# A state-space stack with mixture of experts: where ScalarE's first scaled tiles of each half are written

## What was changed

In each half, ScalarE now scales both outer tiles (j = 0 and j = 3) of the first state and writes them into `acc` itself, where they start the sums; VectorE starts only j = 1 and j = 2 with a plain multiplication. ScalarE takes no tile of the second state: VectorE adds all four. So the first pair of a half uses no `prod` buffer, the second pair is the one into which the later ones are summed, and GpSimd has six pair additions and a join a half where it had seven and a join. The buffers rotate accordingly.

```diff
-V_BUFFER = (0, 1, 2, 1, 2, 1, 2, 1, 2, 1, 0, 1, 0, 1, 0, 1)
+V_BUFFER = (None, 0, 1, 2, 1, 2, 1, 2, None, 1, 2, 0, 2, 0, 2, 0)
 def by_act(tile):
-    return tile[0] == "state" and tile[2] == V_AT[tile[1] % 2]
+    what, k, j = tile
+    if what == "state" and k % STATES < 2:
+        return k % STATES == 0 and j in V_AT
+    return what == "state" and j == V_AT[k % 2]
...
-    return ("join", pair // HALF_Q) if pair % HALF_Q == 0 else ("pair", pair), old < 0
+    return ("join", pair // HALF_Q) if pair % HALF_Q == 1 else ("pair", pair), old < 0
...
-        mine = [(4 * q + V_SUM_AT[q], ("pair", q))] if q % HALF_Q else []
+        mine = [(4 * q + V_SUM_AT[q], ("pair", q))] if q % HALF_Q > 1 else []
...
-            emptied, in_last = emptied_before(q)
-            if k % 2 == 0 and not (kind.first and in_last):
...
-            act.activation(prod[:, V_BUFFER[q], k % 2, :], turn[:, BANK[tile], :], ACT.Copy,
-                           scale=c_now[:, j, n:n + 1]).then_inc(v_done, 1)
+            hf, begins = q // HALF_Q, q % HALF_Q == 0
+            if begins and j == 0 and not kind.first:
+                old = "y", hf, HB - 1
+                behind = TURN_TILES if hf == 0 else 0
+                act.wait_ge(turn_full, turn_base(G, kind) + (ALL_TURNS.index[old] + 1 - behind))
+            if k % 2 == 0 and not begins:
+                emptied, in_last = emptied_before(q)
...
+            out = acc[:, hf, j, :] if begins else prod[:, V_BUFFER[q], k % 2, :]
+            act.activation(out, turn[:, BANK[tile], :], ACT.Copy, scale=c_now[:, j, n:n + 1]).then_inc(v_done, 1)
...
-            total = prod[:, V_BUFFER[q - q % HALF_Q]]
+            total = prod[:, V_BUFFER[q - q % HALF_Q + 1]]
...
-            pool.tensor_tensor(both, both, prod[:, V_BUFFER[hf * HALF_Q]], ALU.add).then_inc(vsum_set, 1)
+            pool.tensor_tensor(both, both, prod[:, V_BUFFER[hf * HALF_Q + 1]], ALU.add).then_inc(vsum_set, 1)
...
+            begun = "state", hf * STATES, j
             first, before = False, ("state", k - 1 - by_act(("state", k - 1, j)), j)
-            if before[1] < hf * STATES:
+            if before[1] < hf * STATES and by_act(begun):
+                dve.wait_ge(v_done, act_base(G, kind) + (kind.turns.by_act[begun] + 1 + C_PROD))
+            elif before[1] < hf * STATES:
```

More of the change, by code:

```diff
@@ L952, in product @@
                 act.wait_ge(c_set, 2 * G + (k // HALF_C + 1))
-            emptied, in_last = emptied_before(q)
-            if k % 2 == 0 and not (kind.first and in_last):
-                behind = in_last and emptied not in SUMS_CARRIED
-                at = SUMS.index(emptied) - len(SUMS) if behind else kind.sums.index(emptied)
-                act.wait_ge(vsum_set, sum_base(G, kind) + (at + 1 + C_PROD))
-            act.activation(prod[:, V_BUFFER[q], k % 2, :], turn[:, BANK[tile], :], ACT.Copy,
-                           scale=c_now[:, j, n:n + 1]).then_inc(v_done, 1)
+            hf, begins = q // HALF_Q, q % HALF_Q == 0
[5 more added lines that the diff above has]
+                emptied, in_last = emptied_before(q)
+                if not (kind.first and in_last):
+                    behind = in_last and emptied not in SUMS_CARRIED
+                    at = SUMS.index(emptied) - len(SUMS) if behind else kind.sums.index(emptied)
+                    act.wait_ge(vsum_set, sum_base(G, kind) + (at + 1 + C_PROD))
+            out = acc[:, hf, j, :] if begins else prod[:, V_BUFFER[q], k % 2, :]
+            act.activation(out, turn[:, BANK[tile], :], ACT.Copy, scale=c_now[:, j, n:n + 1]).then_inc(v_done, 1)
         def take_c(part):
```

## What the kernel has to compute

```python
delta = softplus(einsum('blr,dr->bld', dt, W_dt) + b_dt)
dA  = exp(einsum('bld,dn->bldn', delta, A))
dBu = einsum('bld,bln,bld->bldn', delta, Bm, u)
def step(h, inp):
    dA_t, dBu_t, C_t = inp
    h = dA_t * h + dBu_t
    return (h, einsum('bdn,bn->bd', h, C_t))      # sum over the 16 states n
...
y = (ys + u * Dp) * silu(z)
x = y @ W_out                                      # two such layers, then a soft mixture of experts
```

## Where the time went without the edit

| | before |
|---|---|
| median of 3 runs | 7610.21 us (7609.89 to 7610.93) |
| profiled execution, its own time | 7611.86 us |
| profiled execution, span | 7610.1 us |
| busy over the span: VectorE | 7062.8 us (93%) |
| TensorE matmul | 6973.1 us (92%) |
| GpSimd | 6666.7 us (88%) |
| ScalarE | 6032.5 us (79%) |
| busy in 3000 to 3500 us (500 us of the stack): VectorE | 485.32 us |
| GpSimd | 479.68 us |
| TensorE matmul | 469.03 us |
| ScalarE | 408.47 us |

### Profiler output for the unedited kernel

One profiled execution on the slowest core, in us unless ns is written; L12 is line 12 of the kernel. 1 busy time (PEld: TensorE's weight loads), 2 busy tenths in 40 slices (PEclk: granted clock), 3 DMA queues, 4 the chain that ended last, 5 costly groups with the idle time before them and its releaser, 6 DMA issues. The chain is left out here.

```text
span 7610.1 us, 98947 instructions
## 1 busy us (share of the span) xinstructions
PE 6973.1 (92%) x29580; PEld 3850.2 (51%) x29580; DVE 7062.8 (93%) x6228; ACT 6032.5 (79%) x13267; POOL 6666.7 (88%) x3115
## 2 busy tenths in 40 slices
PE   6899999999999999999999999999999999987899
PEld 3455554545555555555555454545555454454664
DVE  5999999999999999999999999999999999999755
ACT  7888888888888888878788888888788888776564
POOL 5999999999999999999999999999999999998020
PEclk9999999999999999999999999999999999998899
DMA  3222222222222222222222222222222222221765
GB/s 108 78 88 86 79 89 72 82 83 84 86 87 80 82 78 80 86 87 87 82 75 78 69 77 71 73 78 77 70 77 76 71 70 78 73 71 50 265 232 181
DMA packets 282695, 684.05 MB, mean 90 GB/s; under 512 B 37872, under 2 KB 38128, under 8 KB 254384
## 3 DMA queue, kind: packets, MB, share of 16 engines
q1 hardware_dynamic: 252464, 626.31, 24.8%
q10 hardware_dynamic: 29696, 51.40, 1.8%
HBM read 508.76 MB, written 168.82 MB: 89 GB/s over the span
## 5 line engine op out<-in xcount | busy, mean ns | idle before, releaser
L1173 POOL TENSOR_TENSOR bu<-w,b_rep 128x1022 f32<-128x1022 f32 x2048 | 4802.9, 2365 | 319.2 <-DVE h L1290 314.9
L1290 DVE TENSOR_TENSOR_SCAN h<-decay,bu 128x1024 f32<-128x1024 f32 x2048 | 4647.7, 2279 | 164.1 <-ACT decay L929 64.6
L667 PEld LDWEIGHTS turn<-ident_m,h 128*128 128x128 f32 x16384 | 1954.0, 142 | 2677.2 <-issue 1302.1
L929 ACT ACTIVATE decay<-delta,neg_a 128x511 f32<-128x511 f32 x4096 | 2664.8, 684 | 701.2 <-DVE h L1290 694.6
L667 PE MATMUL turn<-ident_m,h 128*128 128x128 f32 x16384 | 2550.4, 280 | 480.7 <-DVE acc L1320 353.7
L1320 DVE SCALAR_TENSOR_TENSOR acc<-turn,c_now,acc 128x512 f32<-128x512 f32 x2816 | 1970.8, 735 | 110.1 <-PE turn L667 109.2
L1215 POOL TENSOR_TENSOR prod<-prod 128x1024 f32<-128x1024 f32 x448 | 1062.6, 2372 | 10.7 <-ACT prod L959 10.7
L589 PE MATMUL proj<-x_conv,w_in 128*128 128x512 f32 x2048 | 1027.7, 599 | 9.3 <-ACT u L826 8.1
L589 PE MATMUL proj<-x_gate,w_in 128*128 128x512 f32 x2048 | 1012.9, 594 | 0.0
L589 PE MATMUL proj<-conv_in,conv_diag 128*128 128x512 f32 x1984 | 985.5, 596 | 29.5 <-ACT halo L819 29.5
L959 ACT ACTIVATE prod<-turn,c_now 128x512 f32<-128x512 f32 x1024 | 696.7, 683 | 287.8 <-PE turn L667 271.1
(11 more groups left out here) (167 smaller groups left out, 5726.5 us busy)
## 6 DMA issues: line engine op xcount, KB each, us to landing
b_rep<-b_rows SPq DMA_DIRECT2D x1024, 256.0 KB, 3.2
u_rows<-u SPq DMA_DIRECT2D x64, 1024.0 KB, 3.9
u_back<-u_rows SPq DMA_DIRECT2D x256, 256.0 KB, 3.5
x_gate<-xt SPq DMA_DIRECT2D x32, 1024.0 KB, 6.0
xt<-stage ACTq DMA_DIRECT2D x128, 256.0 KB, 3.4
x_conv<-xt SPq DMA_DIRECT2D x31, 1024.0 KB, 6.3
x_gate<-in_x_dram SPq DMA_DIRECT2D x16, 1024.0 KB, 5.1
x_l<-in_x_dram SPq DMA_DIRECT2D x16, 1024.0 KB, 10.1
```

Of the source, the lines that this page charges most:

```text
L667: mm = pe.transpose(out[:, b * P:(b + 1) * P], h[:, (G * GROUPS + k) % H_RING, b, j * P:(j + 1) * P], ident[:])
L929: act.activation(decay[:, (G * SLOTS_BODY + s) % DEC_RING, 1:T], delta[:, blk, 1:T], ACT.Exp, scale=neg_a[:, n, blk:blk + 1]).then_inc(dec ...
L1173: pool.tensor_tensor(bu[:, (G * PAIRS + s // 2) % BU_RING, :, 1:T], w[:, blk:blk + 2, 1:T], b_rep[:, g % B_RING, 1:T].unsqueeze(1).to_broa ...
L1290: dve.tensor_tensor_scan(h[:, (G * GROUPS + k) % H_RING, 2 * pr:2 * pr + 2, :].rearrange("p b t -> p (b t)"), decay[:, at:at + 2, :].rearr ...
```

## A guess before measuring

The prediction took VectorE to bound the stack, with its work unchanged. About 7 us of its waits for GpSimd and a microsecond or two from the new order made 7610 less 8, 7602 us, 8 in 10 between 7580 and 7622.

## Measured

The kernel needs nearly the same time, 0.48% less.

| | before | after |
|---|---|---|
| median | 7610.14 us (4 runs, 7609.89 to 7610.93) | 7573.59 us (4 runs, 7571.49 to 7574.10) |
| ratio, 95% interval | | 0.9952 [0.9939, 0.9964] |
| profiled execution, its span | 7610.1 us | 7571.8 us |
| busy: VectorE | 7062.8 us | 7060.1 us |
| GpSimd | 6666.7 us | 6522.4 us |

A forecast was written before the change was run, and what follows sets the result against it.

The forecast's parts named there:

- VectorE sets the pace in the stack.: In the stack, VectorE was taken to set the pace, busy 485.32 of the 500 us from 3000 us.
- What can come back is VectorE's waiting for GpSimd, at most 17.2 us; I count 7.: Over the stack, VectorE's 17.2 us of waits for GpSimd's input bound the gain; a third to a half, 7 us, counted.
- The new order is worth a microsecond or two.: At a half's start, no two scans follow directly, so decay and input are asked less suddenly: a microsecond or two gained.
- The counter-case that I named: Second state's tiles: TensorE delivers one 0.4 us late each half, costing 26 us, 7636 us; slower by over 0.2%: 0.24.
- The 152 us mostly become longer waits of GpSimd for VectorE.: GpSimd loses 64 pair additions of 2.37 us, 152 us of work, which mostly become its longer waits for VectorE.
- VectorE's own work stays the same.: VectorE still takes 96 tiles a chunk; two a half become multiply-and-add at the same cost, 736 against 734 ns.

## Looking back

### Why the prediction was wrong

The forecast was 7602 us, between 7580 and 7622; measured were 7573.6, a gain of 36.5 us where 8 had been expected. The main cause of the gain is the one GpSimd addition of 2.37 us that is gone in the second half of each of the 32 chunks, just ahead of a stretch in which GpSimd, not VectorE, sets the pace. With that one addition put back into the changed kernel, it took 7611.8 us, as before; with that one cut from the kernel before and nothing else changed (most of that pair of tiles is then left out of the sum), 7559.0.

- *"VectorE sets the pace in the stack."* True of the average (485 of 500 us busy, against GpSimd's 480), and false where it mattered. VectorE issues 64 scans a chunk, each over two blocks of channels; they are called pairs 0 to 63 here, the second half from pair 32 on. In one chunk's pairs 44 to 56, GpSimd is busy in the whole stretch and VectorE is not (columns: stretch, its length, then busy us and instructions of PE, PEld, DVE, ACT, POOL, then TensorE's granted clock, the DMA engines' busy share and their GB/s):

```profile
4488.75:4532.69 43.94, 42.48 (x182) 22.90 (x181) 43.48 (x37) 38.17 (x86) 43.94 (x21) 1.00 0.21 70
4593.02:4637.74 44.72, 42.14 (x178) 22.80 (x177) 41.93 (x35) 33.66 (x68) 44.72 (x21) 1.00 0.27 85
```

  These are two stretches of 13 pairs of the kernel before, the first in the first half of a chunk, the second in the second half. GpSimd is full in both. In the first its inputs keep a lead over the scans, 0.74 us at the least (pair 23, mean of the second layer's chunks but the last), and VectorE is busy for 43.48 of 43.94 us; in the second the lead is used up and VectorE is busy for 41.93 of 44.72. So a full engine alone isn't the sign; the lead of what it delivers is. The change in the first half alone left the time at 7610.6 us, in the second half alone it gave 7572.8.

  The Trainium skill, Perfetto Trace Analysis, section Identifying the Most-Contended Engine, takes the engine of highest occupancy as the one to relieve first; over the whole span that is VectorE with 93% against GpSimd's 88%. Here the time fell by 36.5 us with work taken from GpSimd, the less busy of the two, while VectorE's busy time fell by 2.7 us; what relieving VectorE would have given no run shows. Its section Optimization Strategy says that the most contended engine can change from one regime to another and that gaps are to be looked for within the regime; this case's trace agrees: in the 500 us from 3000 us VectorE is the busier (485.32 us against GpSimd's 479.68), in the second stretch above GpSimd is (44.72 us against 41.93).

- *"What can come back is VectorE's waiting for GpSimd, at most 17.2 us; I count 7."* This is the step that failed. The 17.2 us were the waits that the profile puts down to GpSimd. At four places of a chunk (pairs 51, 52, 55 and 56) VectorE idled some 70 us in all (70.3 over pairs 51 to 56), and three quarters of it stood under other names: about 31 us under ScalarE's decay, 17 under TensorE's tiles, 5 under no engine's. Nearly all of it was GpSimd's. The scan waits for several semaphores, and the name given was that of an engine that had long been done. In the chunk looked at, TensorE was named at pair 52, but the tile that the scan needed had been ready for 7.2 us, and the decay for 3.1; ScalarE was named at pair 56, but its decay had been ready for 3.6. GpSimd's inputs ended 0.19 and 0.18 us before these scans. The proof is by removal: with two of GpSimd's additions cut from the kernel before, and no work of ScalarE or TensorE touched, the idle time at these places was 0.5 us, and the kernel took 7534.5 us. The changed kernel has 18.4 of the 70.3 us left, so 51.9 came back.

- *"The new order is worth a microsecond or two."* Wrong in sign. With the same GpSimd additions in the second half the new order took 7548.7 us and the old one 7534.5, so it costs 14.2 us. The forecast had the tiles wrong: in the traces VectorE goes from two, two, two and no tiles between its scans there (pairs 35 to 38) to two, one, two and one, never to none. And it took the tile that was spared for time won. In the second half it won none: VectorE's wait before the second state's first tile rose from 10.8 to 30.1 us, while the tile added at pair 38 cost its full 0.64 us. The counter-case that I named has the sign and the place right and the mechanism wrong: TensorE delivered that tile no later, 3.26 us after the start of scan 36 in both kernels; VectorE only came to it sooner. And it was so in one half of a chunk, not in both.

  With the addition put back this cost is hidden: GpSimd's lead is then cut already at pair 46 (2.6 us, against 4.4 in the changed kernel as it stands; mean of the first layer's chunks), and the kernel took 7611.8 us, no longer than the kernel before. In the changed kernel as it stands the cost shows: 7573.6 us against 7559.0 for the kernel before with the one addition cut. The forecast's sum, with the terms as measured in the traces, would have been 7610 less 52 at pairs 51 to 56, plus 16 at pairs 36 to 43, 7574.

- *"The 152 us mostly become longer waits of GpSimd for VectorE."* Held: its waits for VectorE rose by 107.6 us, from 314.9 to 422.5.

- *"VectorE's own work stays the same."* Held: 7062.8 us busy before, 7060.1 after.

### What to carry to other kernels

Where two engines are nearly full, look not at who is busier on average but at how far ahead of the consumer each input is ready, place by place in the repeating body; an engine's work is worth taking away ahead of where its lead runs out; in the half of the chunk where the lead held, the same instruction taken away was worth nothing here (7610.6 us). A wait for several semaphores is to be checked before it is priced: find when each input really ended, take the one that ended just before the start, whatever name the row bears, and confirm it by shortening that engine's work alone. A tile moved off a full engine buys nothing if the next thing there isn't ready sooner, and costs in full where two instructions followed each other directly.

### What the runs showed of the hardware

VectorE issues 64 scans a chunk, called pairs 0 to 63 here. Where GpSimd's input was the last to come, the scan started 0.183 to 0.187 us after that input ended at pair 56 (31 of the 32 chunks of the kernel before) and 0.197 to 0.201 us after it at pair 55 (the same 31); where ScalarE's decay was the last (pair 3), 0.086 to 0.089 us after it. The Trainium skill, Perfetto Trace Analysis, section Per-instruction lifecycle, says that a semaphore's wait and its spreading fall outside of the window that the profiler reports. The trace agrees in so far as VectorE is idle in these gaps, after the producer's reported end; what fills them no run shows. They are nearly constant from chunk to chunk, while the inputs that did not end the wait were done 3.1 us and more ahead in the chunk looked at, which makes them a mark by which the true releaser can be told.
